# Causal attention with rotary embedding: the swapped halves written by ScalarE, the key's cosine product made by VectorE out of PSUM, row sums from a column of ones in the values

## Chip, cores and metric

One core of a Trainium2 chip. The metric is the device time of one execution in microseconds (us), median of three runs. TensorE (PE), VectorE (DVE), ScalarE (ACT), GpSimd (POOL), SyncE (SP) and the DMA engines each work through their own queue in order, and semaphores tie them together.

## What is computed

Four layers on x of 4 sequences x 1024 rows x 128 columns: attention A, a mixture-of-experts layer, attention B, the mixture-of-experts layer again. The change touches attention B alone:

```
q = h @ Wq -> 8 heads x 128;  k = h @ Wk, v = h @ Wv -> 4 key heads x 128
q = q*cos + rotate_half(q)*sin;  k likewise      # rotate_half(x) = (-x[64:], x[:64])
attn = softmax(where(causal, q k^T / sqrt(128), -inf));  out = (attn v) @ Wo
```

h is the layer-normalised x. Two query heads share one key head.

## The kernel before, in words

The work of attention_b is cut into 16 **groups**, one for each sequence and key head. A group has 9 **units** (LAYOUT and PIECES): each fills one 128 x 1024 PSUM slot psS (three slots) with scores of one or two blocks of 128 query rows of one head, so that every unit has 8 causal tiles. There are 144 units, 16 groups of u = 0 to 8 here. Every fp32 operand is held as an fp16 pair (hi, lo), and each product takes three fp16 matmuls.

For a unit: PE makes the scores (L1153, mask L1155); DVE takes the row maximum (dve_max, L1196); ACT makes exp in place and, with accum_out, the row sum (act_exp, L1241), then the high half p_hi (act_high, L1249); DVE makes p_lo = p - p_hi (dve_low, L1203) and the reciprocal of the row sums (L1204); SP issues two DMA transposes (L1378) of p_hi and p_lo; PE multiplies the transposed halves with the values into psO (pe_values, L1188: 8 tiles x 3 matmuls); DVE scales by the reciprocal and adds into y (dve_add, L1216 and L1219). Wo is already inside the values.

Beside the units runs the preparation of the next groups, in **halves** of 512 columns through the one PSUM bank psP. A group has five projections of two halves: key (i = 0), two query heads (i = 1, 2), two halves of the values (i = 3, 4), from pe_proj (L1167 for key and queries, L1174 for values). ACT empties psP (act_proj): into `straight` (L1257) for key and queries, into v_hi (L1261) for values, after which DVE makes v_lo (dve_v_low, L1233). SP then swaps the two 64-partition halves of `straight` into `swapped` with two DMAs (L1371). POOL makes the **rotation** of each key or query from five operations on 128 x 1024: cosine product (L1397), sine product (L1399), sum as hi (L1403), sum in fp32 (L1404), lo (L1406); a group has three rotations.

The order is written out by hand. PLAN says behind which unit u which half (groups ahead, i, h) is made: one per unit in u = 0 to 7 (queries 0 to 3, values 4 to 7) and both key halves behind u = 8. In unit u the engines go through:

- PE: first half of plan(u); scores of u+3; values of u-1; second half of plan(u), if any.
- ACT: exp of u+1; first half of plan(u); p_hi of u+1; second half of plan(u).
- DVE: p_lo of u and its reciprocal; maximum of u+2; y of u-2; the v_lo of plan(u). After the last unit of a sequence dve_finish (L1225, L182) also adds y to x.
- SP: transposes of u; then the swap of a query or key whose second half was made in unit u. The swap waits for `straight` in the one queue of the transposes.

half_taken lets PE fill psP again only when its last content has been taken (by ACT, for values by DVE as well). Ahead of the first unit the same functions run for group 0 and the key of group 1, between the transposes of x (L1276) and the copies of them (L1345, L1314).

Of the kernel before, what the change touches and what calls it, by code (L numbers as in the profile page):

```python
# [12 lines left out]
P = 128  # L13
# [1042 lines left out]
def attention_b(net):  # L1056
# [15 lines left out]
            6: ((0, 4, 0),), 7: ((0, 4, 1),), 8: ((1, 0, 0), (1, 0, 1))}  # L1072
# [14 lines left out]
    with ExitStack() as ctx:  # L1087
# [9 lines left out]
        v_hi, v_lo = ([sb(f"v_{n}{r}", [P, T, WIDE], F16) for r in range(2)] for n in ("hi", "lo"))  # L1097
# [3 lines left out]
        nmax, rowsum, rinv = (sb(n, [P, NU, 2]) for n in ("nmax", "rowsum", "rinv"))  # L1101
# [8 lines left out]
        s_in, s_raw, s_swap = sem("projected"), sem("straight"), [sem(f"swapped{i}") for i in range(2)]  # L1110
        s_pool, s_rot = sem("pool"), sem("rotated")
# [17 lines left out]
        def half_taken(eng, k):  # L1129

            if k >= 0:
                n, i, h = halves[k]
                if i < ROT:
                    need(eng, s_raw, 2 * (n * ROT + i) + h + 1)
                else:
                    need(eng, s_vlo, 4 * n + 2 * (i - ROT) + h + 1)

# [40 lines left out]
        def pe_values(pe, u):  # L1178
# [20 lines left out]
        def dve_low(dve, u, done):  # L1199
            r, k = u % RING, len(PIECES[u % PER])  # L1200
# [3 lines left out]
            done.step(nc.vector.reciprocal(rinv[:, u, 0:k], rowsum[:, u, 0:k]))  # L1204

        def dve_add(dve, u, done, inverted):

            dve.wait_ge(done.sem, inverted)
            need(dve, s_o, u + 1)
            for z, (g, q, at) in enumerate(PIECES[u % PER]):  # L1210
                out, bank, by = y[:, q, :], psO[:, z * P:(z + 1) * P], rinv[:, u, z:z + 1]
# [17 lines left out]
        def dve_v_low(dve, n, i, h):  # L1229
# [34 lines left out]
        with nc.Block() as block:  # L1264
# [32 lines left out]
            def _(dve):  # L1297
# [20 lines left out]
                for k in range(4):  # L1318
                    dve_v_low(dve, 0, ROT + k // 2, k % 2)
# [146 lines left out]
```

## Time and profile before

| | us |
|---|---|
| runs | 1456.77, 1452.01, 1452.24; median 1452.24 |
| profiled execution, its own time | 1454.99 |
| its span, first to last instruction | 1453.2 |
| DVE busy in the span | 1071.6 (74%) |
| PE busy | 1025.5 (71%) |
| POOL busy | 802.8 (55%) |
| ACT busy | 639.5 (44%) |

The units of attention_b lie between 541.9 us (first p_lo) and 1150 us of the span; its preparation begins at about 491 us. Busy shares over the whole span mix this stage with three others, so the rows below are from inside it. "L1203" is a line of the kernel, "idle before <-X" is how long an engine sat still before a row and what ended that.

### The profile page before, as it was taken

What the parts mean: (1) busy time and instruction counts of PE and PEld (TensorE: products, weight loads), DVE (VectorE), ACT (ScalarE), POOL (GpSimd) and SP (SyncE); (2) the same over time, 40 slices, a digit from 0 to 9 for tenths busy, and PEclk for the clock granted to TensorE, in tenths of its full rate; (3) what the DMA queues carried; (4) which work ended last, traced back from release to release, by engine and by line L of the source; (5) the groups of instructions that cost most, each with busy time, mean ns of one, the idle gap of its engine ahead of it and who ended that gap; (6) DMA issues with size and microseconds to landing.
All of it is one profiled execution on the core that took longest, in us unless ns stands there. A gap on an engine that the chain in (4) does not pass through costs nothing. (4 is left out here: it accounts for less than half of the span.)

```text
span 1453.2 us, 30987 instructions
## 1 busy us (share of the span) xinstructions
PE 1025.5 (71%) x11670; PEld 785.9 (54%) x11670; DVE 1071.6 (74%) x2289; ACT 639.5 (44%) x1210; POOL 802.8 (55%) x446
## 2 busy tenths in 40 slices
PE   1645234269888568888888888888888543389997
PEld 1222033258788435665666665565666432278887
DVE  3588878847777637777877887778778688567777
ACT  1734310023333246666666766666677310033333
POOL 0641110653332099889899888899997011653331
PEclk9977755579999779999999999999999755599999
DMA  8000020010000029999999998999999610011011
GB/s 272 0 0 1 0 59 0 0 37 27 22 25 18 0 68 151 166 166 163 168 167 171 168 163 159 160 163 173 168 164 168 107 44 1 9 36 40 26 39 37
DMA packets 336487, 127.40 MB, mean 88 GB/s; under 512 B 309440, under 2 KB 326848, under 8 KB 336128
## 3 DMA queue, kind: packets, MB, share of 16 engines
q1 hardware_dynamic: 331904, 116.87, 44.4%
q0 software_dynamic: 4480, 9.18, 2.2%
q8 instruction: 61, 1.00, 0.3%
q14 instruction: 42, 0.34, 0.1%
HBM read 19.05 MB, written 6.29 MB: 17 GB/s over the span
## 5 line engine op out<-in xcount | busy, mean ns | idle before, releaser
L1188 PE MATMUL psO<-v_hi,pT_hi 128*128 128x128 f16 x1152 | 207.3, 223 | 73.9 <-DMA pT_lo<-p_lo 70.3
L892 POOL DMA_INDIRECT xg<-xn,idx x140 | 140.0, 1000 | 211.5 <-PE psX L903 163.1
L1203 DVE TENSOR_TENSOR p_lo<-psS,p_hi 128x1024 f16<-128x1024 f32 x144 | 176.0, 1222 | 78.4 <-ACT p_hi L1249 76.7
L1188 PE MATMUL psO<-v_hi,pT_lo 128*128 128x128 f16 x1152 | 207.4, 223 | 0.0
L1188 PE MATMUL psO<-v_lo,pT_hi 128*128 128x128 f16 x1152 | 207.1, 223 | 0.0
L1196 DVE TENSOR_REDUCE nmax<-psS 128x1 f32<-128x1024 f32 (+7 forms) x256 | 180.7, 742 | 10.0 <-PE psS L1155 10.0
L1241 ACT ACTIVATE psS<-psS,nmax 128x1024 f32<-128x1024 f32 (+7 forms) x256 | 184.6, 725 | 7.2 <-DVE nmax L1196 7.1
L1188 PEld LDWEIGHTS psO<-v_hi,pT_hi 128*128 128x128 f16 x1152 | 114.8, 100 | 94.2 <-DMA pT_lo<-p_lo 84.6
L1249 ACT ACTIVATE p_hi<-psS 128x1024 f16<-128x1024 f32 x144 | 147.0, 1021 | 0.9 <-DMA pT_lo<-p_lo 0.6
L1397 POOL TENSOR_TENSOR turned<-straight,cos 128x1024 f32<-128x1024 f32 x48 | 112.9, 2351 | 60.0 <-ACT straight L1257 60.0
L1399 POOL TENSOR_TENSOR swapped<-swapped,sin 128x1024 f32<-128x1024 f32 x48 | 113.5, 2364 | 38.7 <-DMA swapped<-straight 35.6
L1153 PE MATMUL psS<-qk_hi,qk_hi 128*128 128x512 f16 (+3 forms) x384 | 127.3, 331 | 10.4 <-POOL qk_lo L1406 6.4
L937 PE MATMUL psA<-y_hi,place 128*128 128x128 f16 x1024 | 123.0, 221 | 16.3 <-DVE y_lo L1007 15.5
L1153 PE MATMUL psS<-qk_lo,qk_hi 128*128 128x512 f16 (+3 forms) x384 | 126.8, 330 | 0.0
L1153 PE MATMUL psS<-qk_hi,qk_lo 128*128 128x512 f16 (+3 forms) x384 | 124.8, 329 | 0.0
L937 PE MATMUL psA<-y_lo,place 128*128 128x128 f16 x1024 | 122.7, 220 | 0.0
L1403 POOL TENSOR_TENSOR qk_hi<-turned,swapped 128x1024 f16<-128x1024 f32 x48 | 114.5, 2386 | 3.8
L1188 PEld LDWEIGHTS psO<-v_hi,pT_lo 128*128 128x128 f16 x1152 | 115.2, 100 | 0.0
L1188 PEld LDWEIGHTS psO<-v_lo,pT_hi 128*128 128x128 f16 x1152 | 115.0, 100 | 0.0
L1404 POOL TENSOR_TENSOR turned<-turned,swapped 128x1024 f32<-128x1024 f32 x48 | 112.8, 2351 | 0.0
L937 PEld LDWEIGHTS psA<-y_hi,place 128*128 128x128 f16 x1024 | 100.1, 99 | 23.4 <-DVE y_lo L1007 16.0
L992 DVE CAST hid_hi<-hid 128x1024 f16<-128x1024 f32 x68 | 54.9, 807 | 77.1 <-ACT hid L963 77.1
(230 smaller groups left out, 3036.7 us busy)
## 6 DMA issues: line engine op xcount, KB each, us to landing
swapped<-straight SPq DMA_DIRECT2D x96, 256.0 KB, 4.3
w_raw<-in_w SPq DMA_DIRECT2D x2, 2048.0 KB, 10.6
xn<-xs SPq DMA_DIRECT2D x8, 512.0 KB, 3.2
pT_hi<-p_hi SPq DMA_TRANSPOSE x144, 3.6
pT_lo<-p_lo SPq DMA_TRANSPOSE x144, 3.4
xg<-xn,idx POOLq DMA_INDIRECT x140, 2.5
x<-in_x SPq DMA_DIRECT2D x4, 512.0 KB, 6.0
out<-x SPq DMA_DIRECT2D x4, 512.0 KB, 3.2
```

The source lines that it names most:

```text
L892: pool.indirect_dma_start(xg[n % XB][:, c, :], None, xn_dram, bass.IndirectOffsetOnAxis(ap=idx[:, c, r:r + 1], axis=0)).then_inc(s_xg[n % ...
L937: last = pe.matmul(psA[:, t * P:(t + 1) * P], place[u % 2][:, c, t * P:(t + 1) * P], r[u % 2][:, c, :], start=(u == 0 and t % 4 == 0 and c ...
L1153: pe.matmul(bank[:, base + c:base + end], l[r][1 + g][:, rows], rr[r][0][:, c:end], start=(i == 0), stop=(i == 2 and end < width))
L1188: last = pe.matmul(psO[:, z * P:(z + 1) * P], p[:, at + i, :], v[r][:, i, cols], start=(i == 0 and m == 0), stop=(i == q and m == 2))
L1196: last = nc.vector.reduce_max(nmax[:, u, z:z + 1], bank_of(u)[:, columns(at, q)], AX_X, negate=True)
L1203: nc.vector.tensor_tensor(p_lo[r][:], bank_of(u)[:], p_hi[r][:], ALU.subtract).then_inc(s_lo, 1)
L1241: last = nc.scalar.activation(tile, tile, ACT.Exp, bias=nmax[:, u, z:z + 1], scale=1.0, accum_out=rowsum[:, u, z:z + 1])
L1249: nc.scalar.activation(p_hi[r][:], bank_of(u)[:], ACT.Copy).then_inc(s_hi, 1)
L1397: nc.gpsimd.tensor_tensor(from_cos[:], straight[p % 2][:], w["cos"][:], ALU.mult).then_inc(s_pool, 1)
L1399: nc.gpsimd.tensor_tensor(from_sin[:], from_sin[:], w["sin"][:], ALU.mult).then_inc(s_pool, 1)
L1403: nc.gpsimd.tensor_tensor(hi[:], from_cos[:], from_sin[:], ALU.add).then_inc(s_pool, 1)
L1404: nc.gpsimd.tensor_tensor(from_cos[:], from_cos[:], from_sin[:], ALU.add).then_inc(s_pool, 1)
```

## The change

ACT writes the swapped copy itself: two copies of 64 partitions out of psP, crossing halves, beside the straight copy, which is left out for the key. The swap DMAs are gone from SP. For the key, DVE multiplies psP with the cosine directly (dve_key_cos), and POOL has four operations instead of five. psP is then free only when this product is made too. Values get a 129th column (ones in v_hi, zeros in v_lo, set once by POOL), so that the product with the values also gives the row sum in psO; accum_out is gone, and the reciprocal is taken from psO, ahead of the maximum of u+2 and behind a wait for the values of u-2. In PLAN both halves of i = 4 stand behind u = 6 and the key halves behind u = 7 and u = 8. ACT's copies of rotation p wait for all of POOL's steps but the last in rotation p-2.

```diff
-            6: ((0, 4, 0),), 7: ((0, 4, 1),), 8: ((1, 0, 0), (1, 0, 1))}
+            6: ((0, 4, 0), (0, 4, 1)), 7: ((1, 0, 0),), 8: ((1, 0, 1),)}
+    WITH_ONE = P + 1
...
-        v_hi, v_lo = ([sb(f"v_{n}{r}", [P, T, WIDE], F16) for r in range(2)] for n in ("hi", "lo"))
+        v_hi, v_lo = ([sb(f"v_{n}{r}", [P, T, GROUP, WITH_ONE], F16) for r in range(2)] for n in ("hi", "lo"))
...
                     need(eng, s_raw, 2 * (n * ROT + i) + h + 1)
+                    if i == 0:
+                        need(eng, s_kcos, 2 * n + h + 1)
...
-                        last = pe.matmul(psO[:, z * P:(z + 1) * P], p[:, at + i, :], v[r][:, i, cols],
+                        last = pe.matmul(psO[:, z * WITH_ONE:(z + 1) * WITH_ONE], p[:, at + i, :], v[r][:, i, g, :],
...
+        def dve_invert(dve, u, done):
+
+            k = len(PIECES[u % PER])
+            need(dve, s_o, u + 1)
+            sums = psO[:, 0:2 * WITH_ONE].rearrange("p (z c) -> p z c", z=2)[:, 0:k, P]
+            return done.step(nc.vector.reciprocal(rinv[:, u, 0:k], sums))
...
+        def dve_key_cos(dve, n, h):
+
+            p, cols = n * ROT, slice(h * 512, (h + 1) * 512)
+            need(dve, s_raw, 2 * p + h + 1)
+            need(dve, s_rot, p - 1)
+            nc.vector.tensor_tensor(turned[p % 2][:, cols], psP[:], w["cos"][:, cols], ALU.mult).then_inc(s_kcos, 1)
...
-                last = nc.scalar.activation(tile, tile, ACT.Exp, bias=nmax[:, u, z:z + 1], scale=1.0,
-                                            accum_out=rowsum[:, u, z:z + 1])
+                last = nc.scalar.activation(tile, tile, ACT.Exp, bias=nmax[:, u, z:z + 1], scale=1.0)
...
-                need(act, s_swap[p % 2], 32 * (p // 2))
-                need(act, s_pool, 4 * (p - 2) + 1)
-                nc.scalar.activation(straight[p % 2][:, h * 512:(h + 1) * 512], psP[:], ACT.Copy).then_inc(s_raw, 1)
+                p, cols = n * ROT + i, slice(h * 512, (h + 1) * 512)
+                if p >= 2:
+                    need(act, s_pool, pool_steps(p - 1, 0))
+                if i > 0:
+                    nc.scalar.activation(straight[p % 2][:, cols], psP[:], ACT.Copy)
+                nc.scalar.activation(swapped[p % 2][0:HALF, cols], psP[HALF:P, :], ACT.Copy)
+                nc.scalar.activation(swapped[p % 2][HALF:P, cols], psP[0:HALF, :], ACT.Copy).then_inc(s_raw, 1)
...
                     if u < NU:
-                        dve_low(dve, u, done)
-                        inverted.append(done.at)
+                        dve_low(dve, u)
+                    if u >= 2:
+                        inverted = dve_invert(dve, u - 2, done)
                     if u + 2 < NU:
                         dve_max(dve, u + 2)
...
                     turn(u)
-                    for n, i, h in plan(u):
-                        if h == 1:
-                            swap(n, i)
...
+                for r in range(2):
+                    nc.gpsimd.memset(v_hi[r][:, :, :, P:WITH_ONE], 1.0).then_inc(s_one, 1)
+                    nc.gpsimd.memset(v_lo[r][:, :, :, P:WITH_ONE], 0.0).then_inc(s_one, 1)
...
                     need(pool, s_raw, 2 * p + 2)
-                    need(pool, s_rot, p - 1)
-                    nc.gpsimd.tensor_tensor(from_cos[:], straight[p % 2][:], w["cos"][:], ALU.mult).then_inc(s_pool, 1)
-                    need(pool, s_swap[p % 2], 32 * (p // 2 + 1))
+                    if i == 0:
+                        need(pool, s_kcos, 2 * n + 2)
+                    else:
+                        need(pool, s_rot, p - 1)
+                        nc.gpsimd.tensor_tensor(from_cos[:], straight[p % 2][:], w["cos"][:], ALU.mult).then_inc(s_pool, 1)
```

Ahead of the units, DVE makes the first key's two products between the normalisation of sequence 3 and xT_lo of sequence 2, in the order of the diff's `if b == 2`.

## Rows read from the trace of the kernel before

**Rows 1.** Busy time of each engine in 600 to 1100 us: PE, PEld, DVE, ACT, POOL, clock, DMA
```profile
600.00:1100.00 500.00, 426.47 (x4523) 310.05 (x4522) 390.38 (x731) 335.52 (x666) 450.26 (x197) 0.98 0.98 166
```

**Rows 2.** Waits in 541 to 1150 us: who waited for whom, us, times, longest
```profile
PE psO L1188 <- DMA pT_lo<-p_lo: 70.3, 42, 3.4
POOL swapped L1399 <- DMA swapped<-straight: 33.7, 13, 3.5
```

**Rows 3.** Timeline of DVE: start, length, instruction, idle before
```profile
541.86 1.23 DVE L1203 TENSOR_TENSOR p_lo<-psS,p_hi 128x1024 f16<-128x1024 f32 x1 [0.68 <-ACT p_hi L1249]
...
809.81 1.22 DVE L1203 TENSOR_TENSOR p_lo<-psS,p_hi 128x1024 f16<-128x1024 f32 x1 [0.40 <-ACT p_hi L1249]
...
815.11 1.22 DVE L1203 TENSOR_TENSOR p_lo<-psS,p_hi 128x1024 f16<-128x1024 f32 x1 [2.30 <-ACT p_hi L1249]
...
818.20 1.23 DVE L1203 TENSOR_TENSOR p_lo<-psS,p_hi 128x1024 f16<-128x1024 f32 x1
...
823.36 1.23 DVE L1203 TENSOR_TENSOR p_lo<-psS,p_hi 128x1024 f16<-128x1024 f32 x1 [1.78 <-ACT p_hi L1249]
...
834.55 0.68 DVE L1233 TENSOR_TENSOR v_lo<-psP,v_hi 128x512 f16<-128x512 f32 x1
...
855.32 1.23 DVE L1225 SCALAR_TENSOR_TENSOR x<-y,x 128x1024 f32<-128x1024 f32 x1
856.58 1.64 DVE L182 BATCH_NORM_STATS2 x_stats<-x 128x6 f32<-128x128 f32 x8
...
1116.86 1.21 DVE L1203 TENSOR_TENSOR p_lo<-psS,p_hi 128x1024 f16<-128x1024 f32 x1
```

**Rows 4.** Timeline of SP's queue, from the last unit of a group into the next
```profile
812.37 1.10 SPq L1371 DMA_DIRECT2D swapped<-straight  x2
813.57 2.63 SPq L1378 DMA_TRANSPOSE pT_hi<-p_hi  x1
816.24 1.33 SPq L1378 DMA_TRANSPOSE pT_lo<-p_lo  x1
```

**Rows 5.** Timeline of PE, first matmul of each burst
```profile
812.39 0.39 PE L1167 MATMUL psP<-xT_hi,wq_hi 128*128 128x512 f16 x1 [0.69 <-ACT straight L1257]
...
813.05 0.38 PE L1153 MATMUL psS<-qk_hi,qk_hi 128*128 128x512 f16 x1
...
814.47 0.22 PE L1188 MATMUL psO<-v_hi,pT_hi 128*128 128x128 f16 x1
...
815.81 0.38 PE L1167 MATMUL psP<-xT_hi,wq_hi 128*128 128x512 f16 x1
...
819.62 0.23 PE L1188 MATMUL psO<-v_hi,pT_hi 128*128 128x128 f16 x1 [1.60 <-DMA pT_lo<-p_lo]
```

**Rows 6.** Timeline of ACT over one unit
```profile
812.24 0.98 ACT L1241 ACTIVATE psS<-psS,nmax 128x896 f32<-128x896 f32 x1
...
813.47 0.21 ACT L1241 ACTIVATION_READ_ACCUMULATOR psS<-psS,nmax 128x1 f32 x1
813.56 0.60 ACT L1257 ACTIVATE straight<-psP 128x512 f32<-128x512 f32 x1
814.04 1.04 ACT L1249 ACTIVATE p_hi<-psS 128x1024 f16<-128x1024 f32 x1
814.94 0.90 ACT L1241 ACTIVATE psS<-psS,nmax 128x768 f32<-128x768 f32 x1
...
816.65 0.60 ACT L1257 ACTIVATE straight<-psP 128x512 f32<-128x512 f32 x1 [0.24 <-PE psP L1167]
```

**Rows 7.** Timeline of POOL: a key's rotation and the start of the next
```profile
812.42 2.35 POOL L1397 TENSOR_TENSOR turned<-straight,cos 128x1024 f32<-128x1024 f32 x1 [0.90 <-ACT straight L1257]
817.51 2.34 POOL L1399 TENSOR_TENSOR swapped<-swapped,sin 128x1024 f32<-128x1024 f32 x1 [2.74 <-DMA swapped<-straight]
...
826.76 2.35 POOL L1397 TENSOR_TENSOR turned<-straight,cos 128x1024 f32<-128x1024 f32 x1
```

**Rows 8.** Timeline of POOL ahead of the first unit: the first key's fp32 sum
```profile
518.51 2.35 POOL L1404 TENSOR_TENSOR turned<-turned,swapped 128x1024 f32<-128x1024 f32 x1
```

**Rows 9.** Timeline of ACT ahead of the first unit: fifth copy, then x of sequence 2
```profile
513.78 0.60 ACT L1257 ACTIVATE straight<-psP 128x512 f32<-128x512 f32 x1 [1.36 <-DMA swapped<-straight]
...
517.52 1.02 ACT L1345 ACTIVATE xT_hi<-psS 128x1024 f16<-128x1024 f32 x1 [1.11 <-PE psS L1276]
```

More of the change, by code:

```diff
@@ L1100, in attention_b @@
         pT_hi, pT_lo = ([sb(f"pT_{n}{r}", [P, T, P], F16) for r in range(RING)] for n in ("hi", "lo"))
-        nmax, rowsum, rinv = (sb(n, [P, NU, 2]) for n in ("nmax", "rowsum", "rinv"))
+        nmax, rinv = (sb(n, [P, NU, 2]) for n in ("nmax", "rinv"))
         y = sb("y", [P, T, P])
@@ L1109, in attention_b @@
         s_m, s_mhi, s_mlo = sem("m"), sem("m_hi"), sem("m_lo")
-        s_in, s_raw, s_swap = sem("projected"), sem("straight"), [sem(f"swapped{i}") for i in range(2)]
-        s_pool, s_rot = sem("pool"), sem("rotated")
+        s_in, s_raw, s_kcos = sem("projected"), sem("straight_swapped"), sem("key_cos")
+        s_pool, s_rot, s_one = sem("pool"), sem("rotated"), sem("ones_set")
         s_vhi, s_vlo = sem("v_hi"), sem("v_lo")
@@ L1134, in half_taken, with by_head, pool_steps @@
                     need(eng, s_raw, 2 * (n * ROT + i) + h + 1)
+                    if i == 0:
+                        need(eng, s_kcos, 2 * n + h + 1)
                 else:
                     need(eng, s_vlo, 4 * n + 2 * (i - ROT) + h + 1)
+        def by_head(ap):
+            return ap.rearrange("p (t g c) -> p t g c", t=2, g=GROUP)
+        def pool_steps(p, k):
+            return sum(3 if m % ROT == 0 else 4 for m in range(p)) + k
         def turned_done(eng, u):
@@ L1203, in dve_low @@
             nc.vector.tensor_tensor(p_lo[r][:], bank_of(u)[:], p_hi[r][:], ALU.subtract).then_inc(s_lo, 1)
-            done.step(nc.vector.reciprocal(rinv[:, u, 0:k], rowsum[:, u, 0:k]))
+        def dve_invert(dve, u, done):
[3 more added lines that the diff above has]
+            return done.step(nc.vector.reciprocal(rinv[:, u, 0:k], sums))
         def dve_add(dve, u, done, inverted):
             dve.wait_ge(done.sem, inverted)
-            need(dve, s_o, u + 1)
             for z, (g, q, at) in enumerate(PIECES[u % PER]):
-                out, bank, by = y[:, q, :], psO[:, z * P:(z + 1) * P], rinv[:, u, z:z + 1]
+                out, bank, by = y[:, q, :], psO[:, z * WITH_ONE:z * WITH_ONE + P], rinv[:, u, z:z + 1]
                 k = add_of[u, z]
@@ L1260, in act_proj @@
                 need(act, s_o, PER * (n - 1))
-                nc.scalar.activation(flat(v_hi[n % 2][:, 2 * k:2 * k + 2, :]), psP[:], ACT.Copy).then_inc(s_vhi, 1)
+                nc.scalar.activation(v_hi[n % 2][:, 2 * k:2 * k + 2, :, 0:P], by_head(psP[:]), ACT.Copy).then_inc(s_vhi, 1)
         net.raise_sems()
@@ L1312, in _ @@
                 for b in range(B):
+                    if b == 2:
+                        for n, i, h in halves[:2 * ROT]:
+                            dve_proj(dve, n, i, h)
                     dve.wait_ge(s_xhi, ONE + b + 1)
@@ L1364, in _ @@
             def _(sp):
-                def swap(n, i):
-                    if i < ROT:
-                        p = n * ROT + i
-                        need(sp, s_raw, 2 * p + 2)
-                        need(sp, s_pool, 4 * (p - 2) + 4)
-                        for lo, hi in ((0, HALF), (HALF, 0)):
-                            sp.dma_start(swapped[p % 2][lo:lo + HALF, :], straight[p % 2][hi:hi + HALF, :]).then_inc(s_swap[p % 2], 16)
                 def turn(u):
```

32 lines of the change are left out of this document (16 added, 16 removed).

## The prediction

> **What bounds the kernel now.** I read the busy time by stretch first. In the stage of the change no engine is full: POOL has 450 of 500 us, PE 426, DVE 390, ACT 336, and the DMA engines are occupied 0.98 of the time; PE runs at nearly its full clock (granted 0.98) [rows 1]. So the bound is a pattern of waits, and the list of waits names two that end at a DMA: PE stood 70.3 us before products with the values, waiting for the transposed p_lo, and POOL 33.7 us before sine products, for the swap [rows 2]. POOL's wait has slack behind it; hardly anybody in that list waits for POOL. PE's wait is in the loop.
>
> The timeline shows how it comes about. I measure pace by p_lo of one unit to p_lo of the next ("a step"; step u runs from unit u to u+1). From the first unit to unit 135, 15 groups, it is 1116.86 - 541.86 = 575.0 us, 38.3 a group, 4.26 a step [rows 3]. Two things make steps long:
>
> - The swap stands in front of the transposes. p_lo of a group's unit 0 is ready at 811.03, but SP is still at the key's swap, which waited for its `straight` until 812.37; the transpose of p_hi then takes 2.63 us of the queue, where others take 1.3, and that of p_lo is issued at 816.24, over 5 us late [rows 4]. PE's product with the values starts at 819.62 after 1.60 us of idleness [rows 5], PE's next projection is late, ACT empties psP late and then makes p_hi late: step 2 is 5.16 us (818.20 to 823.36, 1.78 of it DVE waiting for p_hi) [rows 3]. Each of the three swaps of a group does this once; undisturbed steps are 3.1 to 3.5.
> - A unit with two halves goes through the one psP one after the other: PE, ACT, PE again. With both key halves behind u = 8, step 0 is 5.30 us (809.81 to 815.11) [rows 3].
>
> **The steps without swaps.** Two chains decide. (a) PE's own round: projection 812.39 to 813.05 = 0.66, scores 1.42, values 1.34 [rows 5]: 3.42 us. (b) A loop over two steps: p_lo 1.22 and 0.06 to its reader, scores 1.42, values 1.34, projection until ACT starts 0.84 (815.81 to 816.65), copy 0.48 (813.56 to 814.04), p_hi until DVE starts 1.07 (814.04 to 815.11) [rows 3, 5, 6]: 6.43 us, 3.2 a step, below PE's round. DVE has 3.09 us of work in a step (815.11 to 818.20), and with a v_lo of 0.68, of which some 0.1 overlaps, 3.6 [rows 3].
>
> **Part by part.**
>
> - *Swaps gone:* 96 DMAs leave SP's queue and the DMA engines. What is left, two issues of 1.33 [rows 4] in a step of over 3.4, is no bound. Transposes then go out when p is there. A p_lo transpose lands 3.38 us after its issue (816.24 to about 819.6, from rows 4 and 5), and PE wants it a whole step later: nothing is late, and the idleness of 70.3 us is gone.
> - *Two more copies in a query's half.* No row has a copy of 64 partitions. The nearest is the one of 128 partitions and the same 512 columns, 0.48 from start to start [rows 6]. Ends: 0.24 each, if half the rows cost half, and 0.60, if nothing overlaps. I take 0.48, since the columns are the same. They lie in loop (b), because p_hi comes after them in ACT's queue: (6.43 + 2 x 0.48) / 2 = 3.70 a step, in steps 0 to 3. Ends: 3.46 (PE's round nearly) and 3.82.
> - The Trainium skill (ScalarE: Activation LUTs, What ACT_TABLE_LOAD costs) gives 186 + 0.833 N ns for a copy with immediates and 93 ns of overlap back to back, without a term for partitions: 0.52 for 512 columns. By it the step would be 3.74, and the group 0.2 longer than below. The row's 0.60 for one copy agrees with it within 3%.
> - *ACT's own round:* exp of two pieces 1.32 (812.24 to 813.56), less the two accumulator reads, of which about 0.1 each stands between instructions, so 1.12; three copies 1.44; p_hi 0.90 (814.04 to 814.94) [rows 6]: 3.46. It is covered by 3.70. The saved reads are worth nothing on the path; without them ACT would be at 3.66 and still covered.
> - *Key cosine on DVE:* 2 products a group of 512 columns out of PSUM, nearest v_lo with the same columns and sources, 0.68 [rows 3]. DVE's steps 7 and 8 become 3.4 to 3.65, instead of 3.4. I take 3.5 each. POOL loses one product of 2.35 of its three rotations: a key's rotation without it is 826.76 - 817.51 = 9.25, a query's 2.3 more [rows 7]: 9.25 + 2 x 11.55 = 32.4 a group, under what the others need. ACT's stricter wait for POOL: the second query's copies (about 8.7 us into the group) need the key's fp32 sum (7.1 us in, as the rotation starts with the group): met, with 1.6 to spare.
> - *The plan:* two value halves behind u = 6. From p_lo of unit 6: 1.28 + 1.42 + 1.34 until PE starts the second half, 0.84 to ACT, 0.60 copy, 0.68 v_lo, and only then p_lo of unit 7: 6.1 us [rows 3, 5, 6]. This bubble is worse than the one of 5.30 that the key had, since DVE stands in the chain too. Step 0 has a single half now and is 3.8.
> - *The reciprocal* waits for the values of u-2 and holds the maximum of u+2. Those values end about 0.7 us before DVE gets there (loop (b) puts them at 4.2 after p_lo of u-1, DVE is there at 3.7 + 1.14): 0 on the path; without that cover each 0.1 costs 0.1 in steps of DVE's bound. Reading PSUM costs it at most some 0.05. *Column 129:* each matmul streams 1/128 more of 56 ns (1.34 us for 24), 0.01 us a step. *Memsets* of 16 elements run while POOL has nothing to do.
>
> **Group after:** steps 0 to 3: 3.8 + 3 x 3.70 = 14.9; steps 4 and 5: 3.6 + 3.5 = 7.1; step 6: 6.1; steps 7 and 8: 7.0; sum 35.1, and 0.1 for what the parts leave over: 35.2. Fourteen such groups and a last one without a key (34.1) give 526.9. Where a sequence ends, DVE has 1.23 + 1.64 us more [rows 3]; these now fall into a tight loop and add 2.2 each, three times: 533.5 against 575.0, a gain of 41.5.
>
> **Ahead of the first unit it gets slower.** Copies of the second query (fifth copy, 513.78) waited for a swap [rows 9]. They now wait for the first key's fp32 sum, which ends at about 520.9 [rows 8], as the sine product starts no earlier: two key halves go PE, ACT, DVE in turn. From there three copies, the next projection, three copies and the transposes of x bring the copy of sequence 2 from 517.52 [rows 9] to about 525.5, 8 us later. Key 1 adds its longer chain (0.5 more on ACT, 0.7 on DVE): 9 us in all.
>
> Sum: 1454.99 (the profiled execution's own time) - 41.5 + 9 = 1422.5. The median of the runs is 2.75 lower, so 1419.7: I say 1420.
>
> **Rivals.**
>
> 1. *More is won (chance 0.14).* Half copies at 0.24 take 0.24 off each query step, 0.9 a group, and if half of the bubble in step 6 is made up in the steps around it, 1.3 more: 15 x 2.2 = 33 us from the step costs, of which I would believe 25: 1395. For it: steps of 3.1 exist. Against: PE's round of 3.42 and DVE's 3.6 leave little to make up with.
> 2. *The swap was hidden (0.16).* The 5 us steps might be loop (b) and the projections rather than the transposes. The swaps go, little comes back: a group gains 1 us or less, 15 in all, the start costs 9: about 1446, and up to 1461 with no gain. For it: POOL is 90% busy and every swap has slack on its own. Against: the 1.60 us before 819.62 is put down to the transpose, and the issue of it stands behind the swap.
> 3. *Slower: PE streams the values at half rate (0.12).* With rows of 129 fp16, the second head's values start 258 bytes in, off any 4-byte boundary. Every fp16 operand in this trace starts on one, so no row excludes a cost. If each such matmul took double, the 1.34 us burst becomes 2.68 for u = 5 to 8 and half of that more in u = 4: some 5 us a group, 1 of which is covered. Group 39.3: 14 x 39.3 + 38.2 + 6.6 = 595 against 575, and the start: 1481. It decides from about 0.6 of that price on, where the gain of 32.5 is used up. The Trainium skill (SBUF — State Buffer, Operand start alignment) allows fp16 to start at any multiple of 2 bytes and says that its runs timed nothing; by it the change is legal, and the price stays open.
>
> **Chances.** My forecast (1405 to 1438) 0.58, rival 1 0.14, rival 2 0.16 (a third of it under 1445, half within 0.5%), rival 3 0.12. A difference under 0.5% (7.3 us) can't be told from none. Faster 0.58 + 0.14 + 0.05 = 0.77; same 0.08; slower 0.12 + 0.03 = 0.15. The range reaches from rival 1's 1396 to 1446, which takes in the lower end of rival 2, and leaves out rival 3 and the rest.
>
> **What would show it.** Right: PE's waits for p_lo's transposes near zero; SP's transposes about 1.3 us each; from p_lo to p_lo 3.7 in steps 0 to 3 and about 6 in step 6; 35 us a group; first p_lo near 551 instead of 541.86; POOL some 32 us a group and idle for the key. Wrong: matmuls of the values over 60 ns apart (rival 3); copies of half the partitions far from 0.60; steps of 5 us that remain with transposes on time (rival 2).

## The result, and the profile after

The changed kernel takes 1470.49 us (median of 1466.65 to 1474.62; the kernel before beside it 1452.12), a ratio of 1.0127 [1.0085, 1.0169]: it is 1.3% slower, where 1420 us, a gain of 2.2%, was forecast. The profiled executions differ by 1466.65 - 1454.99 = 11.7. This stage has all of it: from its first matmul to its last y it takes 672.6 us instead of 659.9 (+12.7), and what lies ahead of it ends 1.0 earlier. The medians differ by 18.4, since the profiled execution of before was 2.9 above its median and that of after 3.8 below.

Of the waits (541 to 1170 us; who waited, for whom, us in total, times, longest) these matter:

```profile
POOL swapped L1423 <- DVE turned L1257: 84.6, 15, 7.5
DVE p_lo L1214 <- ACT p_hi L1277: 70.6, 68, 1.7
PE psO L1199 <- DVE y L1235: 24.5, 75, 2.2
PE psO L1199 <- DMA pT_lo<-p_lo: 1.3, 1, 1.3
```

The wait that the forecast aimed at is gone: 70.3 us before [rows 2], 1.3 now. POOL waits for the key, with nobody behind it. PE's wait for y has grown from 3.3 us in 4 times to 24.5 in 75. The forecast has no such wait; most of the 75 are short, and they hardly stand out by their sum. SP's queue shows why the old wait went (start, length):

```profile
857.21 1.23 SPq L1403 DMA_TRANSPOSE pT_hi<-p_hi  x1
858.49 1.33 SPq L1403 DMA_TRANSPOSE pT_lo<-p_lo  x1
```

No swap stands in front, and the 2.63 of [rows 4] is gone. Over the whole trace of before, the 44 transposes of p_hi that were issued right behind a swap took a median of 2.55 us and the other 99 in its units 1.28; in after the median of all 144 is 1.23, though a few still take 2 us and more. The engines' busy time (PE, PEld, DVE, ACT, POOL, clock, DMA) beside [rows 1]:

```profile
600.00:1100.00 500.00, 441.87 (x4506) 301.44 (x4505) 406.19 (x760) 398.91 (x588) 419.82 (x183) 1.00 0.72 125
```

ACT has 63 us more, POOL 30 less, the DMA share fell from 0.98 to 0.72, and again nobody is full. It is a pattern of waits, so we go to DVE's timeline, p_lo to p_lo, as in [rows 3]:

```profile
819.60 1.23 DVE L1214 TENSOR_TENSOR p_lo<-psS,p_hi 128x1024 f16<-128x1024 f32 x1 [0.35 <-ACT p_hi L1277]
820.75 0.16 DVE L1221 RECIPROCAL rinv<-psO 128x2 f32<-128x2 f32 x1
820.82 1.27 DVE L1207 TENSOR_REDUCE nmax<-psS 128x1 f32<-128x768 f32 x2
822.01 0.60 DVE L1235 SCALAR_TENSOR_TENSOR y<-psO,rinv,y 128x128 f32<-128x128 f32 x2
823.82 1.23 DVE L1214 TENSOR_TENSOR p_lo<-psS,p_hi 128x1024 f16<-128x1024 f32 x1 [1.21 <-ACT p_hi L1277]
...
827.86 1.23 DVE L1214 TENSOR_TENSOR p_lo<-psS,p_hi 128x1024 f16<-128x1024 f32 x1 [1.03 <-ACT p_hi L1277]
...
832.05 1.23 DVE L1214 TENSOR_TENSOR p_lo<-psS,p_hi 128x1024 f16<-128x1024 f32 x1 [1.45 <-ACT p_hi L1277]
...
843.04 1.22 DVE L1214 TENSOR_TENSOR p_lo<-psS,p_hi 128x1024 f16<-128x1024 f32 x1
...
849.25 0.69 DVE L1249 TENSOR_TENSOR v_lo<-psP,v_hi 128x512 f16<-128x512 f32 x1 [2.41 <-ACT v_hi L1292]
849.86 1.22 DVE L1214 TENSOR_TENSOR p_lo<-psS,p_hi 128x1024 f16<-128x1024 f32 x1
```

In the steps with a query, DVE stands still 1 to 1.5 us each time until ACT has made p_hi, and these three steps take 4.22, 4.04, 4.19 (forecast 3.70). From 843.04 to 849.86 is step 6, 6.82 (forecast 6.1). ACT in the first of these steps, beside [rows 6], and PE where the values of the same unit start, beside [rows 5]:

```profile
819.47 1.23 ACT L1270 ACTIVATE psS<-psS,nmax 128x896 f32<-128x896 f32 x2
820.93 0.60 ACT L1286 ACTIVATE straight<-psP 128x512 f32<-128x512 f32 x1 [0.23 <-PE psP L1177]
821.54 0.59 ACT L1287 ACTIVATE swapped<-psP 64x512 f32<-64x512 f32 x1
822.15 0.59 ACT L1288 ACTIVATE swapped<-psP 64x512 f32<-64x512 f32 x1
822.76 1.02 ACT L1277 ACTIVATE p_hi<-psS 128x1024 f16<-128x1024 f32 x1
```
```profile
822.75 0.22 PE L1199 MATMUL psO<-v_hi,pT_hi 128*128 128x129 f16 x1 [0.28 <-DVE y L1235]
```

The copies are as long as the one before was (0.60), but they stand 0.61 apart and not 0.48. And PE's values start 3.15 after p_lo's start (822.75 - 819.60), when y is done, and not 2.70, when the scores are.

The stage as a whole, worked out from the starts of all 144 p_lo (steps are medians over groups 2 to 15; a plain group is one without the end of a sequence; the start is from the stage's first matmul to the first p_lo), for the kernels that the next section explains:

```
                     start  steps 0 to 8                                   plain group  15 groups
before                51.1  5.30 3.09 5.34 3.34 5.21 3.51 4.89 3.39 3.40   38.3 (mean)  575.0
after                 63.2  4.21 4.04 4.20 3.90 3.51 3.58 6.81 3.27 4.04   37.56        574.3
e4_no_swap            51.9  5.29 3.09 3.78 3.34 3.51 3.50 3.64 5.14 3.40   34.7         525.9
e8_act_swap_alone     63.7  6.59 4.08 4.17 4.08 3.51 3.50 3.63 3.37 4.74   37.68        578.4
e1_max_first          64.3  4.25 4.14 4.24 3.90 3.65 3.65 6.88 3.32 4.13   38.15        583.6
e2_y_first            64.4  4.05 3.90 3.90 3.90 3.65 3.65 6.11 3.32 3.87   36.34        552.9
e3_accumulator        64.6  4.22 4.08 4.13 4.08 3.51 3.50 6.69 3.27 4.00   37.50        574.8
e7_old_plan           64.4  3.91 4.63 3.90 4.07 3.52 3.58 3.71 3.41 7.32   37.75        570.8
e12_three_full        62.5  3.92 3.53 3.90 3.53 3.66 3.65 6.11 3.32 3.64   35.25        538.5
e10_start_spread      59.2  3.66 3.65 3.52 3.59 3.66 3.65 6.11 3.32 3.87   35.02        534.3
```

### The profile page after: what moved, and what is told of

Same layout as the page of the kernel before. It is cut to its first block and busy times, and to the rows that moved or that the text cites. A ratio compares the mean times of both kernels' runs of the same rounds, so it can differ in the third digit from the quotient of the medians.

```text
span 1464.8 us, 30803 instructions
## 1 busy us (share of the span) xinstructions
PE 1045.3 (71%) x11670; PEld 774.6 (53%) x11670; DVE 1089.6 (74%) x2321; ACT 717.2 (49%) x1114; POOL 767.3 (52%) x434
## 5 line engine op out<-in xcount | busy, mean ns | idle before, releaser
L1199 PE MATMUL psO<-v_hi,pT_hi 128*128 128x129 f16 x1152 | 204.0, 220 | 29.1 <-DVE y L1235 24.5
L1199 PE MATMUL psO<-v_hi,pT_lo 128*128 128x129 f16 x1152 | 204.2, 220 | 0.0
L1199 PE MATMUL psO<-v_lo,pT_hi 128*128 128x129 f16 x1152 | 204.1, 220 | 0.0
L1270 ACT ACTIVATE psS<-psS,nmax 128x1024 f32<-128x1024 f32 (+7 forms) x256 | 173.2, 717 | 20.0 <-DVE nmax L1207 19.6
L1163 PE MATMUL psS<-qk_hi,qk_hi 128*128 128x512 f16 (+3 forms) x384 | 127.4, 332 | 28.9 <-DVE p_lo L1214 28.7
L970 ACT ACTIVATE y_hi<-psY,weight 128x128 f16<-128x128 f32 x128 | 40.0, 363 | 158.6 <-PE psY L923 158.6
L958 ACT ACTIVATE xg_hi<-psX 128x256 f16<-128x256 f32 x70 | 26.5, 379 | 184.9 <-PE psX L903 184.9
## 6 DMA issues: line engine op xcount, KB each, us to landing
w_raw<-in_w SPq DMA_DIRECT2D x2, 2048.0 KB, 10.4
```

The source lines that it names most:

```text
L1163: pe.matmul(bank[:, base + c:base + end], l[r][1 + g][:, rows], rr[r][0][:, c:end], start=(i == 0), stop=(i == 2 and end < width))
L1199: last = pe.matmul(psO[:, z * WITH_ONE:(z + 1) * WITH_ONE], p[:, at + i, :], v[r][:, i, g, :], start=(i == 0 and m == 0), stop=(i == q and ...
```

## The experiments

**1. The swaps alone.** Was the swap the cause of the long steps, or was it hidden (rival 2)? e4 is the kernel before without them, e8 the kernel before with only ACT's two half copies in their place.

```diff
 e4_no_swap
-                need(act, s_swap[p % 2], 32 * (p // 2))
-                need(act, s_pool, 4 * (p - 2) + 1)
+                need(act, s_pool, 4 * (p - 2) + 2)
...
-                        for lo, hi in ((0, HALF), (HALF, 0)):
-                            sp.dma_start(swapped[p % 2][lo:lo + HALF, :], straight[p % 2][hi:hi + HALF, :]).then_inc(s_swap[p % 2], 16)
...
+                    nc.gpsimd.tensor_tensor(from_sin[:], straight[p % 2][:], w["sin"][:], ALU.mult).then_inc(s_pool, 1)
```
```diff
 e8_act_swap_alone (the swap is taken out of SP as in e4)
-                need(act, s_swap[p % 2], 32 * (p // 2))
-                need(act, s_pool, 4 * (p - 2) + 1)
-                nc.scalar.activation(straight[p % 2][:, h * 512:(h + 1) * 512], psP[:], ACT.Copy).then_inc(s_raw, 1)
+                need(act, s_pool, 4 * (p - 2) + 4)
...
+                nc.scalar.activation(straight[p % 2][:, cols], psP[:], ACT.Copy)
+                nc.scalar.activation(swapped[p % 2][0:HALF, cols], psP[HALF:P, :], ACT.Copy)
+                nc.scalar.activation(swapped[p % 2][HALF:P, cols], psP[0:HALF, :], ACT.Copy).then_inc(s_raw, 1)
```

> The kernel before without any swap: the sine product reads the straight copy, so the rotation is computed from the unswapped halves. Theory (the swaps stood ahead of the transposes and made the 5 us steps): steps 2, 4 and 6 of a group fall from about 5 us to 3.1 to 3.6, step 0 stays near 5.3, a group takes 33 to 35 us instead of 38.3, and the whole is 45 to 70 us faster than before. Rival (the swap was hidden, the steps are long for another reason): a group stays within 1 us of 38.3.

> The kernel before with the swapped copies on ScalarE and no swap DMAs, and nothing else of the change: five GpSimd operations, accumulated row sums, the old plan. Theory (ScalarE is full in the query steps: 1.32 exp, 3 x 0.61 copies, 0.92 p_hi): query steps 4.1 to 4.3 us, both halves of the key behind unit 8 now a chain over six copies, step 0 about 6.5 to 7, a group 36 to 38 us. Rival (what costs is the 129th column and the reciprocal out of PSUM): a group at 35 us or less, since this kernel has neither.

e4: 1408.55 us, 0.9722 [0.9687, 0.9757] of before, so 42.6 us less, a little under the 45 to 70 expected. Steps 2 and 4 fall from 5.3 and 5.2 to 3.8 and 3.5, a group from 38.3 to 34.7, 49 us over 15 groups. The swap was the cause; it was not hidden. e4 takes away at once all that the swap does (its place in SP's queue, its transfers, ACT's and POOL's waits for it), so it shows the swap and not by itself the place in the queue; for that speak the 2.55 and 1.28 above and PE's waits for p_lo's transposes. Waits of e4 (541 to 1150 us), where 70.3 stood in [rows 2]:

```profile
PE psS L1153 <- POOL qk_lo L1390: 23.4, 12, 3.4
...
PE psO L1188 <- DMA pT_lo<-p_lo: 3.3, 3, 2.1
```

With the swap gone the next in line is POOL: in step 7 (5.14) PE waits for a rotation.

e8: 1470.4 us, 1.0137 [1.0095, 1.0178], the time of the whole change. Against e4, which has no swap at all, its 15 groups take 52.5 us more and its start 11.8; the swap on SP had cost 49 in the groups and nothing at the start (51.1 with it, 51.9 without). So the swap as ACT does it costs more than it gave back on SP, and the rest of the change (key cosine, plan, column of ones) was worth nothing in sum: after is 4.1 us ahead of e8 in the 15 groups and 4.0 behind it in the last units. Step 0, with two key halves of three copies each, takes 6.59; in after it is 4.21, and step 6 has the bubble.

**2. Where y stands on DVE.** psO is one buffer. PE fills it for u-1 only after DVE has read u-2 out of it, and DVE does that after p_lo, reciprocal and maximum. The change moves the reciprocal; e1 puts it behind the maximum, e2 puts y ahead of it, e11 makes e2's edit in the kernel before.

```diff
 e1_max_first
-                    if u >= 2:
-                        inverted = dve_invert(dve, u - 2, done)
                     if u + 2 < NU:
                         dve_max(dve, u + 2)
                     if u >= 2:
+                        inverted = dve_invert(dve, u - 2, done)
                         dve_add(dve, u - 2, done, inverted)
```
```diff
 e2_y_first
                     if u >= 2:
                         inverted = dve_invert(dve, u - 2, done)
+                        dve_add(dve, u - 2, done, inverted)
                     if u + 2 < NU:
                         dve_max(dve, u + 2)
                     if u >= 2:
-                        dve_add(dve, u - 2, done, inverted)
```
```diff
 e11_before_y_first
+                    if u >= 2:
+                        dve_add(dve, u - 2, done, inverted[u - 2])
                     if u + 2 < NU:
                         dve_max(dve, u + 2)
                     if u >= 2:
-                        dve_add(dve, u - 2, done, inverted[u - 2])
```

> The changed kernel with the maximum of u+2 ahead of the reciprocal of u-2, y still behind both. Theory (values, reciprocal, maximum, y and the next values form a ring of 3.58 us through the one psO): the ring opens; the steps of the last group fall from 3.58 to 2.9 to 3.1 us (4 to 5 us less in all), step 5 to about 3.5, the query steps stay at 4.0 to 4.2 because ScalarE is full, a group takes 37.0 to 37.5 us. Rival (the reciprocal's place is free): all steps as in the changed kernel, 3.58 in the last group too.

> The changed kernel with reciprocal and y of u-2 ahead of the maximum of u+2. Theory (TensorE's values of u-1 wait for y of u-2, ready only 3.05 us after p_lo starts): that wait of 24.5 us in all goes, query steps go to ScalarE's own 4.0 us and not below, step 6 from 6.8 to about 6.4, last group to about 3 us a step, a group 36.3 to 37.2 us, 10 to 20 us less than the changed kernel in all. Rival (the maximum, now 0.7 us later, holds exp): steps get longer, 38 us or more a group.

> The kernel before with y of u-2 ahead of the maximum of u+2, nothing else. Theory (before, the long steps are the swaps' and the short ones are set by TensorE's own round of 3.4 us, where y of u-2 is ready before TensorE gets to the values): a group stays between 37.5 and 38.5 us, the time within 0.5% of before; what the order of y costs is an effect of the change. Rival (y's place cost before as well): a group at 37 us or less, 1% faster.

e2: 1447.07, 0.9978 [0.9957, 0.9999] of before and 23 us under after, more than the 10 to 20 expected. Query steps fall to 3.90, step 6 from 6.81 to 6.11. PE's wait in it:

```profile
PE psO L1199 <- DVE y L1235: 3.1, 3, 1.1
```

24.5 in 75 have become 3.1 in 3. So the wait for y was a branch of the loop that sets the pace. e1: 1481.14, 1.0213 [1.0179, 1.0248]: y is later still, PE waits 28.7 us in 79 times, and a group is 38.15 where 37.0 to 37.5 was expected: the ring that this order opens was not what bound the groups. It helps only in the last group, where nothing is projected: 3.05 a step instead of 3.58. e11: 1452.11, 1.002 [0.9999, 1.0041], 38.3 a group: where the swap sets the pace, the place of y is worth nothing, so only the changed kernel has this bound.

**3. The row sums by the accumulator.** e3 takes the column of ones back.

```diff
 e3_accumulator
-    WITH_ONE = P + 1
+    WITH_ONE = P
...
+                last = nc.scalar.activation(tile, tile, ACT.Exp, bias=nmax[:, u, z:z + 1], scale=1.0,
+                                            accum_out=rowsum[:, u, z:z + 1])
...
+            done.step(nc.vector.reciprocal(rinv[:, u, 0:k], rowsum[:, u, 0:k]))
```

> The changed kernel with the row sums from accum_out again: 128 columns of values, the reciprocal behind p_lo out of SBUF; swapped copies, key cosine and plan stay. Theory (the column of ones brings ScalarE 0.1 us a unit and costs the ring through psO): last group back to 2.9 us a step (4 us less in all), query steps 4.1 to 4.3, step 6 at 6.4 to 6.8, a group 37.4 to 38.0 us; in all within 0.4% of the changed kernel. Rival (the 129th column and the reciprocal out of PSUM are what made the change lose): a group at 35 to 36 us, 20 us or more faster than the changed kernel.

1469.14, 1.0108 [1.0068, 1.0148]; a group 37.50 against 37.56. The column of ones neither costs nor brings anything there. In the last group it costs: after runs at 3.58 a step, e3 at 2.90. DVE's timeline of after and PE's first matmul of the values show the ring:

```profile
1143.07 0.17 DVE L1221 RECIPROCAL rinv<-psO 128x2 f32<-128x2 f32 x1 [0.57 <-PE psO L1199]
1143.15 1.27 DVE L1207 TENSOR_REDUCE nmax<-psS 128x1 f32<-128x896 f32 x2
1144.34 0.60 DVE L1235 SCALAR_TENSOR_TENSOR y<-psO,rinv,y 128x128 f32<-128x128 f32 x2
```
```profile
1145.08 0.22 PE L1199 MATMUL psO<-v_hi,pT_hi 128*128 128x129 f16 x1 [0.64 <-DVE y L1235]
```

Values end, reciprocal, maximum, y, values: 1145.08 - 1143.07 = 2.01, then 24 matmuls and the hand-over, 1.57, together the step of 3.58. From unit 135's p_lo to the last y after takes 35.2 us and e3 31.3. Each waits for the one before, though the maximum has nothing to do with the others.

**4. The copies.** Why 0.61 apart? e5 copies without crossing; e6 makes one copy of all 128 partitions in place of the two halves; e12 has three copies of 128 partitions, and e2's order. What these three leave out is said in their expectations.

```diff
 e5_uncrossed
-                nc.scalar.activation(swapped[p % 2][0:HALF, cols], psP[HALF:P, :], ACT.Copy)
-                nc.scalar.activation(swapped[p % 2][HALF:P, cols], psP[0:HALF, :], ACT.Copy).then_inc(s_raw, 1)
+                nc.scalar.activation(swapped[p % 2][0:HALF, cols], psP[0:HALF, :], ACT.Copy)
+                nc.scalar.activation(swapped[p % 2][HALF:P, cols], psP[HALF:P, :], ACT.Copy).then_inc(s_raw, 1)
```
```diff
 e6_full_copy (the same two lines out)
+                nc.scalar.activation(swapped[p % 2][:, cols], psP[:], ACT.Copy).then_inc(s_raw, 1)
```
```diff
 e12_three_full (the same two lines out; y first, as e2)
+                nc.scalar.activation(spare[p % 2][:, cols], psP[:], ACT.Copy)
+                nc.scalar.activation(swapped[p % 2][:, cols], psP[:], ACT.Copy).then_inc(s_raw, 1)
```

> The changed kernel with the two copies of 64 partitions not crossed (0 to 63 onto 0 to 63, 64 to 127 onto 64 to 127), so that the rotation is computed from unswapped halves. What it tells is why a copy takes 0.61 us from start to start in the changed kernel and 0.48 before. If crossing halves is the cause, all three copies are 0.48 apart, query steps 3.8 to 3.9 us. If any change of the first partition between one instruction and the next is the cause, the first of the two is 0.48 behind the straight copy, the second and p_hi 0.61 behind theirs, query steps 4.0 to 4.1 us. If neither, all stay at 0.61.

> The changed kernel with one copy of all 128 partitions in place of the two of 64, so that the rotation is computed from unswapped halves. Theory (ScalarE's three unoverlapped copies of 0.61 make the query steps): two copies at 0.48 each, 0.87 us less in ScalarE's chain, query steps 3.6 to 3.75 us, a group 35.0 to 36.0 instead of 37.56 us. Rival (y of u-2 in front of the values is the bound by itself): query steps stay above 3.9.

> e2_y_first with as many ScalarE copies as the change has, each over all 128 partitions (straight, a spare tile, and the swapped tile without swapping, so that the rotation is computed from unswapped halves). Theory (two things were missing in the forecast of 35.2 us a group: y in front of the values, and copies 0.61 apart because the first partition changes from one instruction to the next): copies 0.48 to 0.50 apart, query steps 3.65 to 3.75 us, step 6 at 6.1, a group 35.0 to 35.6 us, so the forecast's own number comes out. Rival (a third thing is missing): a group stays near the 36.34 of e2_y_first.

ACT in e5, then in e12:

```profile
867.99 0.60 ACT L1286 ACTIVATE straight<-psP 128x512 f32<-128x512 f32 x1 [0.23 <-PE psP L1177]
868.48 0.58 ACT L1287 ACTIVATE swapped<-psP 64x512 f32<-64x512 f32 x1
869.07 0.59 ACT L1288 ACTIVATE swapped<-psP 64x512 f32<-64x512 f32 x1
869.69 1.02 ACT L1277 ACTIVATE p_hi<-psS 128x1024 f16<-128x1024 f32 x1
```
```profile
870.76 0.60 ACT L1288 ACTIVATE spare<-psP 128x512 f32<-128x512 f32 x1 [0.51 <-PE psP L1178]
871.26 0.59 ACT L1289 ACTIVATE swapped<-psP 128x512 f32<-128x512 f32 x1
871.74 1.03 ACT L1278 ACTIVATE p_hi<-psS 128x1024 f16<-128x1024 f32 x1
```

In e5 partitions 0 to 127 and then 0 to 63 stand 0.49 apart; where the first partition goes from 0 to 64, and back to 0 for p_hi, it is 0.59 and 0.62. In e12 it never changes: 0.50 and 0.48. So the overlap of these instructions is lost when the first partition changes; half the rows cost as much as all of them. The rows of after tell input and output apart: from `straight` to the first half copy only the input's first partition changes (0 to 64), from the second to p_hi only the output's (64 to 0), and both stand 0.61 apart. But a change of the output's alone does not always do it. In e8 and e7 an exp, which writes PSUM and not SBUF, follows a second half copy 14 times each, and there the overlap is kept every time (e8's rows):

```profile
825.94 0.59 ACT L1259 ACTIVATE swapped<-psP 64x512 f32<-64x512 f32 x1
826.43 0.96 ACT L1241 ACTIVATE psS<-psS,nmax 128x896 f32<-128x896 f32 x1
```

Why p_hi loses it there and exp does not stays open. e5 takes 1472.64 (one run; a group 37.19), e6 1431.97 (one run; 35.47), e12 1427.65 (one run). e12 has the same number of copies as after, each of the length that the forecast took, and y out of the loop: its group is 35.25. Its query steps alternate between 3.9 and 3.5 and average 3.72, where 3.65 to 3.75 was expected of each.

**5. The plan.** e7 puts PLAN back.

```diff
 e7_old_plan
-            6: ((0, 4, 0), (0, 4, 1)), 7: ((1, 0, 0),), 8: ((1, 0, 1),)}
+            6: ((0, 4, 0),), 7: ((0, 4, 1),), 8: ((1, 0, 0), (1, 0, 1))}
```

> The changed kernel with the old plan: one value half behind units 6 and 7, both key halves behind unit 8. Theory (two halves behind one unit go through psP one after the other, and a key half is now two copies of 0.61 and a product): step 6 falls from 6.8 to 3.6, the two steps around unit 8 rise from 4.0 and 4.2 to 10.5 to 11.5 together, a group 37.3 to 38.8 us, so the plan moved is worth less than 1.5 us a group either way. Rival (the new plan is what made the change lose): a group at 36 us or less.

1472.13 (one run), a group 37.75 against 37.56. The bubble moves from step 6 (6.81) to step 8 (7.32). By the medians the new plan is worth 0.2 a group, by the mean of the plain groups 0.5 (38.1 against 37.6, since every fourth one of e7 takes 38.6). Over the 15 groups it is worth nothing: e7's sum is 570.8 and after's 574.3, because the last of the 15 takes 33.5 in e7 and 38.0 in after, and those with the end of a sequence 39.5 and 40.9.

**6. A version that beats both.** e9 is e2 with DVE making the cosine product of every rotation, so that ACT needs no `straight` at all and POOL has four operations throughout. e10 is e9 with the two halves of key 0 and of each query interleaved with the transposes at the start.

```diff
 e9_all_cos (with e2's order)
-            if i == 0:
-                dve_key_cos(dve, n, h)
-            elif i >= ROT:
+            if i < ROT:
+                dve_key_cos(dve, n, i, h)
+            else:
...
-                if i > 0:
-                    nc.scalar.activation(straight[p % 2][:, cols], psP[:], ACT.Copy)
...
+                    need(pool, s_kcos, 2 * p + 2)
```
```diff
 e10_start_spread (PE; ACT the same, DVE at b = 2 and 3)
-                    if b == 1:
-                        for n, i, h in halves[:2 * ROT]:
-                            pe_proj(pe, n, i, h)
+                    for n, i, h in {1: halves[:2], 2: halves[2:4]}.get(b, ()):
+                        pe_proj(pe, n, i, h)
```

> y ahead of the maximum as in e2_y_first, and VectorE makes the queries' cosine products out of PSUM too, so that the straight copy is gone: ScalarE has two copies in a query step, GpSimd four operations in every rotation. Theory (ScalarE full at 3.98 us in query steps): ScalarE's round 3.4, VectorE's 3.65 to 3.7 decides all steps but step 6 at 6.1, a group 35.0 to 35.6 us, in all 12 to 20 us faster than e2_y_first, 1.2 to 1.8% faster than before. Rival (the chain through psP with its third engine decides): query steps at 4 us or more, no gain over e2_y_first.

> e9_all_cos, and ahead of the first unit the halves of group 0 are spread between the transposes of x: two behind sequence 1, two behind sequence 2, the rest behind sequence 3. Theory (the start is one chain through psP, 64 us from its first matmul to the first p_lo against 51 before): the transposes and copies of sequences 2 and 3 go beside it, 3 to 7 us come back at the start, groups stay at 35.0; in all about 1420 to 1425 us, 1.9 to 2.2% faster than before. Rival (the first rotations on GpSimd set the start): within 1 us of 64.

e9: 1427.39, 0.9826 [0.9788, 0.9863]; e10: 1423.54, 0.9824 [0.9804, 0.9845], the shortest time here of a kernel that leaves nothing out, though less of a gain than the 1.9 to 2.2% expected. e9's busy times between 600 and 1100 us:

```profile
600.00:1100.00 500.00, 460.82 (x4830) 323.34 (x4829) 466.49 (x863) 393.99 (x566) 377.31 (x165) 0.99 0.78 134
```

DVE, 81% busy in after, has 93% here: with 35.0 a group there is little left but the bubble of step 6. e10 cuts the start from 63.8 to 59.2; beside before, the two ratios are the same within their intervals, so in the whole time that gain is not shown.

## Why the prediction was wrong

*What bounds the kernel* was right. The swaps ahead of the transposes made steps 2 and 4 long; taking them away gives 49 us over the groups (e4). SP's issues and PE's wait came out as forecast.

*The sum over the group failed in loop (b)*, "p_lo 1.22 and 0.06 to its reader, scores 1.42, values 1.34, ...", and in two ways. Per plain group 37.56 was measured and 35.2 forecast.

- The loop has a second branch. The values wait for the scores of u+3 and for y of u-2. y ends 3.01 after p_lo's start (822.01 + 0.60 - 819.60), and the values start at 3.15. With it two steps are 3.15 + 1.37 + 0.84 + 1.83 + 1.06 = 8.25 (start of the values, values, projection, copies and p_hi; 0.84 is the forecast's own term); 4.22 + 4.04 = 8.26 was measured. The forecast looked at the reciprocal's own wait ("0 on the path") and not at who waits behind y. In before the branch was there too, and covered: PE waited for y 4 times, 3.3 us in all. In step 6 it is the same: the values start 3.34 after p_lo and not 2.70, and the step is 6.81 for 6.1. e2 takes it out: 1.22 a group, and step 6 is 6.11.
- The copies are 0.61, not 0.48. That was a mis-sized term, and the forecast had 0.60 as its upper end ("if nothing overlaps") and chose the other since the columns were the same: 3.82 a step. The straight copy ahead of them lost its overlap as well, 1.83 for the three, which makes 3.90 (3.89 from the rounded terms). ACT's own round, forecast at 3.46 and covered, is 1.23 + 1.83 + 0.92 = 3.98, as long as a step, so it has no slack left. e12 against e2: 1.09 a group.

1.22 + 1.09 = 2.31 of the 2.36 missed, and e12's 35.25 (one run) is the forecast's 35.2: the rest of the working of a plain group held. Fourteen plain groups: 33.0 us.

*The last of the 15 groups* was to be 34.1 and took 37.98. Of these 3.9, 2.4 are what every group missed; the other 1.5 are its own. Without a key half behind p_lo of unit 7, PE stood idle for 2.55 us, and in the stretch behind that its granted clock was 0.61, so for most of it the lower of its two levels, 1.2 GHz (columns as in the row of windows above):

```profile
1118.00:1120.80 2.80, 0.27 (x3) 0.00 (x0) 1.86 (x4) 2.46 (x4) 2.72 (x2) 1.00 0.25 46
1120.80:1125.20 4.40, 4.38 (x34) 3.09 (x35) 2.55 (x4) 2.40 (x3) 0.69 (x1) 0.61 0.97 108
```

The scores took 2.69 there (1120.82 to 1123.51) and not 1.42, and the step 5.14 where it is 4.04 in the other groups. e2 and e12 have the same long step (5.11 and 5.13), so this is no matter of y or of the copies.

*The ends of the sequences* cost 3.4 each and not 2.2, 3.5 in all: the add of y to x takes 2.91 in these, not 1.23, since POOL is in the middle of an operation (last section). The 1.23 of [rows 3] was the short one of three. In before the other two ends have

```profile
705.12 2.58 DVE L1225 SCALAR_TENSOR_TENSOR x<-y,x 128x1024 f32<-128x1024 f32 x1
1009.62 2.67 DVE L1225 SCALAR_TENSOR_TENSOR x<-y,x 128x1024 f32<-128x1024 f32 x1
```

*The start* was to cost 9 and cost 12.1. The forecast's chain went through POOL's first sum; in truth it goes through psP. ACT's copies there, beside [rows 9]:

```profile
506.19 0.59 ACT L1287 ACTIVATE swapped<-psP 64x512 f32<-64x512 f32 x1 [0.26 <-PE psP L1177]
...
511.41 0.59 ACT L1287 ACTIVATE swapped<-psP 64x512 f32<-64x512 f32 x1 [4.03 <-PE psP L1177]
...
514.90 0.60 ACT L1286 ACTIVATE straight<-psP 128x512 f32<-128x512 f32 x1 [2.30 <-PE psP L1177]
...
518.26 0.60 ACT L1286 ACTIVATE straight<-psP 128x512 f32<-128x512 f32 x1 [1.55 <-PE psP L1177]
...
526.79 1.02 ACT L1378 ACTIVATE xT_hi<-psS 128x1024 f16<-128x1024 f32 x1
```

From the first copy to x of sequence 2 is 20.60; before it was 10.23 (507.29, the first copy of the kernel before, to 517.52 [rows 9]). The two key halves now stand 5.22 and 3.49 before their successors, since psP waits for DVE's cosine product, the first until 509.83 (509.15 + 0.68; DVE first normalises x of sequence 3). Four query halves follow 3.36 apart (in before three such gaps were 5.5 in sum): copies of 1.82, and a projection of 1.47 until ACT starts (513.43 to 514.90), where the loop has 0.84. That is the clock again: in this stretch 0.61 was granted, mostly the lower level of 1.2 GHz, in before 0.79. DVE, PE and the windows of after, and then the window of before:

```profile
509.15 0.68 DVE L1257 TENSOR_TENSOR turned<-psP,cos 128x512 f32<-128x512 f32 x1
```
```profile
513.43 0.58 PE L1177 MATMUL psP<-xT_hi,wq_hi 128*128 128x512 f16 x1 [2.06 <-ACT swapped L1288]
```
```profile
505.00:520.00 15.00, 5.49 (x12) 1.00 (x10) 4.57 (x11) 6.79 (x11) 6.44 (x3) 0.61 0.00 0
```
```profile
505.00:520.00 15.00, 8.64 (x32) 3.94 (x31) 7.52 (x14) 5.63 (x8) 8.49 (x4) 0.79 0.28 70
```

10.4 of the 12.1 lie there, 1.9 in what follows (key 1's halves, forecast 1.2), less 0.1 ahead of it. The key's cosine product is not what the start needs to be this long: e8, which has none on DVE, has a start of 63.7. There ACT's copies of the fifth half do wait for POOL's first fp32 sum, 2.82 us, as the forecast had it for the changed kernel, and the granted clock between 505 and 535 us is 0.50.

*The account:* 14 x 2.36 + 3.9 + 3.5 + 3.1 at the start, and 1.3 in the tail behind unit 135, where the forecast had nothing, are 44.8; the stage was forecast at -32.5 and came out at +12.7, 45.2 apart.

*The rivals.* Rival 1 (half copies at 0.24) is false: half the partitions cost the same. Rival 2 (the swap was hidden) is false in its cause, by e4, though its time of up to 1461 is the nearest. Rival 3 (values at half rate) is false (its price was added up wrongly too: 1.34 in each of units 5 to 8 and 0.67 in unit 4 are 6.0 a group, not 5):

```profile
L1199 PE MATMUL psO<-v_hi,pT_hi x1152: 217/220/315, 559.8 to 1161.3; 128*128 128x129 f16 x192
```

(ns, least, median, most). In before the median is 219, and 24 matmuls take 1.37 for 1.34. From the first to the last matmul of a burst it is 1.30 for units of the first head and 1.30 to 1.32 for those with the second, where e3 with 128 columns has 1.28 for both: the column and the odd start together cost at most 0.04 us a unit. What made it slower was none of the rivals but two small terms in one loop, together 0.4 us in a query step, and the start. Had the copies' 1.83 been carried to the time (3.90 a step), the group would have been 36.0 and the forecast 12 us later, inside the range; e2, which has this fault alone, has 36.3. The branch through y was in no part of the range.

*Open.* What the start would cost with PE at its full clock was not tried, nor the last group's bubble by itself. Neither was a kernel in which DVE's add and POOL's operations are kept apart on purpose. When ACT's overlap is lost is known for the pairs shown alone.

## What to carry to other kernels

A wait is priced by a loop, and a loop has a branch for every buffer that is handed back: before a cover is taken away, list for the engine that gets faster each semaphore it needs next, with the time at which its giver is done, not only the one in the list of waits. Moving work from an idle queue to an engine whose instruction stands in the loop adds its whole length to the loop in every unit that has it, so compare it with a bound run in which the work is left out (e4) and one in which only the move is made (e8). On an engine that works in order, what frees a shared buffer goes ahead of what merely prepares the next one: y ahead of the maximum was one moved line and 23 us in the changed kernel, and nothing in the kernel before (e11), where another wait set the pace.

## What the runs showed of the hardware

- ACT's copies of 512 columns out of psP stand 0.48 to 0.50 ahead of the next copy, p_hi or exp if both start at partition 0. They stand 0.59 to 0.62 ahead of it in every pair of these runs in which the first partition of the input changes between 0 and 64, and also where only the output's does and the next is p_hi, which writes SBUF; where the next is exp, which writes PSUM, it is 0.49 (e7, e8). The Trainium skill (ScalarE: Activation LUTs, What ACT_TABLE_LOAD costs) has back-to-back instructions overlap by some 93 ns and names no condition on their partitions; the trace agrees for the first kind (0.60 long, 0.48 to 0.50 apart) and not for the second. 64 partitions take as long as 128 (0.59, 0.60).
- DVE's add with both inputs in SBUF and POOL's operations take turns. In after, DVE, then POOL, at the end of a sequence:

```profile
864.43 2.90 DVE L1241 SCALAR_TENSOR_TENSOR x<-y,x 128x1024 f32<-128x1024 f32 x1
```
```profile
864.12 2.13 POOL L1430 TENSOR_TENSOR qk_lo<-turned,qk_hi 128x1024 f16<-128x1024 f32 x1
866.21 3.32 POOL L1422 TENSOR_TENSOR turned<-straight,cos 128x1024 f32<-128x1024 f32 x1
```

  The same in e2:

```profile
853.03 1.22 DVE L1241 SCALAR_TENSOR_TENSOR x<-y,x 128x1024 f32<-128x1024 f32 x1
```
```profile
853.11 3.12 POOL L1430 TENSOR_TENSOR qk_lo<-turned,qk_hi 128x1024 f16<-128x1024 f32 x1
```

  In after the add starts 0.31 us into POOL's operation and ends 1.1 after that one's end (867.33, 866.25); POOL's next takes 3.32 for 2.35. In e2 it starts 0.08 ahead of POOL's: it keeps its 1.22, and POOL's takes 3.12 for 2.13. In both, the one that comes second loses about what the other still had to do: up to 1.7 us for DVE, 1.0 for POOL. The Trainium skill (GPSIMD Engine Reference, Specifications) says that POOL shares its SBUF interfaces with VectorE and contends with DVE instructions that have two inputs in SBUF; the trace agrees, and gives the size. p_lo, with one input in PSUM, is 1.21 to 1.23 throughout.
- PE's granted clock was 0.61 between 505 and 520 us of after, where before, with more matmuls in the same 15 us, had 0.79. PE had been idle for 2 to 4 us between bursts there. At the lower level, 1.2 GHz, three matmuls of 512 columns took 1.47 us until ACT started, and 0.85 in the loop (824.12 to 824.97), where it was 1.00. That the slower hand-overs brought the clock down is read from this order; no run changed the one without the other.
